# Attention and mixture-of-experts layer, one core: every loop written out, row maxima 20 steps ahead, 12 weight buffers, one buffer in the last stage

### What is the reference?

```python
q = (x @ WQ.T + bQ).reshape(b, t, 16, 16).transpose(0, 2, 1, 3)      # k and v alike
scores = jnp.einsum('bhqd,bhkd->bhqk', q, k) / 4 + rel_bias           # causal mask
out = softmax(scores) @ v                                            # then @ WO.T + bO
x = layernorm(x + out)
vals, idx = jax.lax.top_k((xf @ Wr.T).T, 128)                        # for each of 48 experts
h = gelu(einsum('ecd,esdm->ecsm', xf[idx], W1) + b1)                 # 4 slices, 256 wide
y = (einsum('ecsm,esmk->ecsk', h, W2) + b2) * softmax(vals)
x = layernorm(x + zeros.at[idx].add(y))
```

### What does the change do?

Every hardware loop of every engine becomes a Python loop, so that each round has its own instructions. The maxima move from 40 steps ahead to 20; the turning of maxima and outputs gets places by step in the group. Twelve weight buffers replace four: 3 are loaded during attention, 9 while the selection runs, and the other 36 experts in 2 transfers each instead of 5, with 2 adjacent rows of W1 in one partition (the tokens are turned with stride 2 to match). Gathers run 6 experts ahead, the copies of indices go from GpSimd to VectorE, the scaled output has 4 buffers instead of 2. The last stage loads all 8 chunks at once into one buffer of their own, with 4 adjacent rows to a partition, and ScalarE instead of VectorE applies the normalisation.

```diff
-            with pe.Fori(0, 3) as i:
-                schedule((1 + 2 * i, 1))
-                schedule((2 + 2 * i, 0))
+            for i in range(3):
+                group_pe(1 + 2 * i, 1)
+                group_pe(2 + 2 * i, 0)
...
+AHEAD = 20
+ROWS_AT = {5: (0, 2), 21: (0, 3), 25: (1, 0), 33: (1, 1)}
+OUT_AT = {1: (-1, 3), 5: (0, 0), 13: (0, 1), 25: (0, 2)}
+def max_step(t):
+    return ((t + AHEAD) // GROUP_STEPS,) + unit_of_step((t + AHEAD) % GROUP_STEPS)
+def body_steps(g):
+    return range(GROUP_STEPS - AHEAD if isinstance(g, int) and g < 0 else 0, GROUP_STEPS)
...
+                max_rows(g, p, 2)
+                store_att(g, hg, p, 0)
+                store_att(g, hg, p, 1)
                 if has_two_on:
                     sp.wait_ge(s["negmax_done"], NQB * g + NQB)
                     load_bias_q(hg + 1, p)
-                    for c in range(4):
+                max_rows(g, p, 3)
...
-            for sl in range(S):
-                sp.dma_start(w1_sb[:, n, sl, :, :],
-                             W1[bass.ds(e, 1), sl].rearrange("e (t p) m -> p (e t) m", p=P)).then_inc(w_loaded[n], 16)
+            sp.dma_start(w1_of[n][:, :, :, :], W1[e:e + 1].rearrange("e s (p t) m -> p (e s) t m", p=P)
+                         ).then_inc(w_loaded[n], 16)
...
+            for e in range(LOW, WBUF):
+                expert_load(sp, e, e)
...
-            with sp.Fori(0, E // NBUF - 1) as i:
-                for n in range(NBUF):
-                    sp.wait_ge(s["yT_ready"], NBUF * i + n + 1)
-                    expert_load(sp, NBUF * i + NBUF + n, n)
+            for k in range(E - WBUF):
+                sp.wait_ge(s["yT_ready"], k + 1 + LATER * k // (E - WBUF - 1))
+                expert_load(sp, WBUF + k, k % WBUF)
...
-            def gather(e, n):
-                nc.gpsimd.tensor_copy(idx_c[:, n, :], idx[:, bass.ds(e, 1)]).then_inc(s["idx_copied"], 1)
+            def gather(e, j):
                 hold(pool, s["idx_copied"], e + 1, s["pool_passed"])
...
-                return flat[bass.ds(c * FT * P, FT * P), :].rearrange("(v p) n -> p v n", p=P)
+                return flat[bass.ds(c * FT * P, FT * P), :].rearrange("(p v) n -> p v n", v=FT)
...
+            def fin_norm(c, pieces):
+                act.wait_ge(s["fin_shift"], c + 1)
+                for v in pieces:
+                    last = nc.scalar.activation(fin[:, c, v], fin[:, c, v], ACT.Identity, bias=fshift[:, c, v:v + 1],
+                                                scale=frstd[:, c, v:v + 1])
+                last.then_inc(s["fin_done"], 1)
```

More of the change, by code:

```diff
@@ L52 @@
 NBUF = 4
-WLOADS = S + 1
+WBUF, LOW = 12, 3
+LATER = 8
+GAHEAD = 6
+NIDX = 8
+WLOADS = 2
 PAIR = 2 * P
 PAIRS = T // PAIR
-FBUF, FT = 4, 4
+FT = 4
 CHUNKS = TILES // FT
@@ L83, in max_chunk, with unit_of_step, has_max, has_rows @@
     return (kt % 4, kt // 4) if kt < 4 * qb else (4 * qb + 3 - kt, qb)
-def ring_places(first_rows, rows, first_out, out, has_max, shift):
-    order = []
[L92 to L99, removed]
+def unit_of_step(t):
+    qb = max(q for q in range(NQB) if SCORE_STEPS[q] <= t)
+    return qb, t - SCORE_STEPS[qb]
+def max_step(t):
+    return ((t + AHEAD) // GROUP_STEPS,) + unit_of_step((t + AHEAD) % GROUP_STEPS)
+def has_max(g, t):
+    return not isinstance(g, int) or 0 <= g + max_step(t)[0] < GROUPS
+def has_rows(g, t):
+    return t in ROWS_AT and (not isinstance(g, int) or 0 <= g + ROWS_AT[t][0] < GROUPS)
+def has_out(g, t):
+    return t in OUT_AT and (not isinstance(g, int) or g + OUT_AT[t][0] >= 0)
+def body_steps(g):
+    return range(GROUP_STEPS - AHEAD if isinstance(g, int) and g < 0 else 0, GROUP_STEPS)
+def ring_places(g, shift):
+    order = []
+    for t in body_steps(g):
+        if has_max(g, t):
+            order += [(t, h) for h in range(HG)]
+        if has_rows(g, t):
+            order.append(("rows", t))
+        if g != -1 and has_out(g, t):
+            order.append(("out", t))
     return {key: ((r + shift) % 3, order[r - 3] if r >= 3 else 3 - r) for r, key in enumerate(order)}
[L103 to L106, removed]
+BEFORE = ring_places(-1, 0)
+FIRST = ring_places(0, len(BEFORE))
+STEADY = ring_places(1, 0)
+LAST = ring_places(GROUPS - 1, 0)
 assert (len(BEFORE) + len(FIRST)) % 3 == 0 and len(STEADY) % 3 == 0
@@ L192, in moe_layer @@
         x1_stored = [s["x1_stored0"], s["x1_stored1"]]
-        w_loaded = [s[f"w_loaded{n}"] for n in range(NBUF)]
+        w_loaded = [sem(f"w_loaded{w}") for w in range(WBUF)]
         gathered = [s[f"gathered{n}"] for n in range(NBUF)]
-        acc_loaded = [s[f"acc_loaded{n}"] for n in range(FBUF)]
+        acc_loaded = [sem(f"acc_loaded{c}") for c in range(CHUNKS)]
         with ExitStack() as st:
@@ L216, in moe_layer @@
             v_st = sp_("v_st", [P, 2, 4, 4, HG, 32], F32)
-        w1_sb = sb("w1_sb", [P, NBUF, S, DT, M], F32)
-        w2_sb = sb("w2_sb", [P, NBUF, S, 2 * KO], F32)
+        w1_of = [sb(f"w1_{w}", [P, S, DT, M], F32) for w in range(LOW)]
+        w2_of = [sb(f"w2_{w}", [P, S, 2 * KO], F32) for w in range(LOW)]
         with ExitStack() as st:
@@ L283, in moe_layer @@
         gate_c = sc("gate_c", [P, NBUF, 1], F32)
[L284 to L291, removed]
+        y_sb = sc("y_sb", [P, NBUF, D], F32)
+        with ExitStack() as hs:
+            sh = sb_in(hs)
+            w1_of += [sh(f"w1_{w}", [P, S, DT, M], F32) for w in range(LOW, WBUF)]
+            w2_of += [sh(f"w2_{w}", [P, S, 2 * KO], F32) for w in range(LOW, WBUF)]
+        fin = sc("fin", [P, CHUNKS, FT, D], F32)
+        fstats = sc("fstats", [P, CHUNKS, FT, 6], F32)
+        fmv = sc("fmv", [P, CHUNKS, FT, 2], F32)
+        fvar = sc("fvar", [P, CHUNKS, FT], F32)
+        fstd = sc("fstd", [P, CHUNKS, FT], F32)
+        frstd = sc("frstd", [P, CHUNKS, FT], F32)
+        fshift = sc("fshift", [P, CHUNKS, FT], F32)
         block = ctx.enter_context(nc.Block())
         def expert_load(sp, e, n):
-            for sl in range(S):
-                sp.dma_start(w1_sb[:, n, sl, :, :],
-                             W1[bass.ds(e, 1), sl].rearrange("e (t p) m -> p (e t) m", p=P)).then_inc(w_loaded[n], 16)
-            sp.dma_start(w2_sb[:, n, :, :],
-                         W2[bass.ds(e, 1)].rearrange("e s (p j) k -> p (e s) (j k)", p=P)).then_inc(w_loaded[n], 16)
+            sp.dma_start(w1_of[n][:, :, :, :], W1[e:e + 1].rearrange("e s (p t) m -> p (e s) t m", p=P)
+                         ).then_inc(w_loaded[n], 16)
+            sp.dma_start(w2_of[n][:, :, :], W2[e:e + 1].rearrange("e s (p j) k -> p (e s) (j k)", p=P)
+                         ).then_inc(w_loaded[n], 16)
         @block.sync
@@ L383, in store_pair @@
                         load_x(n + 2, u)
-            with sp.Fori(0, 2) as i:
+            for i in range(0, 2):
                 store_pair(i, 0, True)
@@ L428, in phase @@
                 next_hg = hg + p
[L429 to L442, removed]
+                if has_before:
+                    store_att(g - 1, hg - 1 + p, 1 - p, NQB - 1)
+                    if has_next:
+                        sp.wait_ge(s["pv_done"], GROUP_STEPS * g)
+                        load_bias_k(next_hg, 1 - p)
+                        load_values(next_hg, 1 - p)
+                max_rows(g, p, 2)
+                store_att(g, hg, p, 0)
+                store_att(g, hg, p, 1)
                 if has_two_on:
@@ L446, in phase @@
                     load_bias_q(hg + 1, p)
-                    for c in range(4):
+                max_rows(g, p, 3)
+                if has_next:
+                    max_rows(g + 1, 1 - p, 0)
+                store_att(g, hg, p, 2)
+                for c in range(4):
+                    if c == 2 and has_next:
+                        max_rows(g + 1, 1 - p, 1)
+                    if has_two_on:
                         sp.wait_ge(s["s_ready"], 2 * (GROUP_STEPS * g + SCORE_STEPS[3] + 4 * c + 4))
@@ L460, in _ @@
             load_values(0, 1)
[L461 to L464, removed]
+            for n in range(LOW):
                 expert_load(sp, n, n)
             phase(0, 0, 0)
-            with sp.Fori(0, 2) as i:
+            for i in range(2):
                 phase(1 + 2 * i, i, 1)
@@ L499, in _ @@
             next_tokens(1)
-            with sp.Fori(0, PAIRS - 2) as i:
+            for i in range(0, PAIRS - 2):
                 next_tokens(i + 2)
@@ L563, in _ @@
             for b in range(B):
-                with pool.Fori(0, 2) as i:
+                for i in range(0, 2):
                     for u in range(2):
@@ L599, in _ @@
                 split_max(unit)
-            with pool.Fori(NQB, NQB * GROUPS) as unit:
+            for unit in range(NQB, NQB * GROUPS):
                 split_max(unit)
@@ L611, in _ @@
             add_output_bias(0)
-            with pool.Fori(1, PAIRS) as i:
+            for i in range(1, PAIRS):
                 add_output_bias(i)
@@ L617, in _, with scatter @@
```

(210 more changed lines are left out.)

137 lines of the change are left out of this document (41 added, 96 removed).

### What did one profiled run look like?

The page is one execution under the profiler, slowest core; times in us unless marked ns, Lnnn a source line. Parts: engine busy times, 40 slices in busy tenths (PEclk is TensorE's granted clock), DMA queues, the critical chain, the costliest instruction groups (busy, mean ns, idle before and its releaser), DMA issues.

```text
span 1703.1 us, 36927 instructions
## 1 busy us (share of the span) xinstructions
PE 1431.1 (84%) x12032; PEld 672.1 (39%) x12032; DVE 1096.2 (64%) x3118; ACT 742.0 (44%) x1186; POOL 241.1 (14%) x381
## 2 busy tenths in 40 slices
PE   6888999999999899999899999897900099998980
PEld 4451133333333233333333333223700098888870
DVE  5559978778788688778678778201789822222226
ACT  2440045555556455555456556574400044444430
POOL 3332000000000000000000000001300134444440
PEclk9995589999999999999999999998955599999995
DMA  6999500311312212303203200002630069899966
GB/s 211 338 350 280 190 6 5 117 54 46 91 43 73 66 39 74 95 9 91 78 9 91 80 5 5 8 8 72 216 111 0 7 197 255 253 260 255 258 162 203
DMA packets 199015, 200.55 MB, mean 118 GB/s; under 512 B 30320, under 2 KB 188016, under 8 KB 197776
## 3 DMA queue, kind: packets, MB, share of 16 engines
q1 hardware_dynamic: 189648, 186.01, 35.5%
q0 software_dynamic: 9216, 12.59, 4.0%
HBM read 145.56 MB, written 57.14 MB: 119 GB/s over the span
## 4 chain that ended last, share of the span: by engine, by line
PE 52%; DMA 14%; DVE 14%; issue 10%; ACT 6%; POOL 2%; POOLq 0%; SPq 0%; DVEq 0%; ACTq 0%
PE banks L1188 14%; PE banks L1227 14%; PE banks L1238 13%; DMA summed<-y_sb,idx_s 13%; ACT probs L690 5%; PE banks L1202 5%; DVE dump L860 4%; DVE top_i L985 2%; DVE top_v L982 2%; DVE logits L989 2%; POOL parts L569 2%; PE banks L1322 2%; PE banks L1388 2%; DVE mpart L864 1%; PE banks L1250 1%
## 5 line engine op out<-in xcount | busy, mean ns | idle before, releaser
L690 ACT ACTIVATE probs<-banks 128x1024 f32<-128x1024 f32 (+3 forms) x640 | 538.6, 893 | 501.9 <-PE banks L1202 408.7
L860 DVE CUSTOM_DVE_ANT_0 dump<-banks,bq_sb 128x512 f32<-128x512 f32 (+3 forms) x896 | 519.5, 630 | 114.7 <-PE banks L1227 113.4
L1227 PE MATMUL banks<-K,Q 96*128 96x512 bf16 (+3 forms) x1280 | 473.1, 378 | 16.5 <-issue 9.8
L1188 PE MATMUL banks<-Q,K 99*128 99x512 bf16 (+3 forms) x1280 | 402.9, 352 | 19.4 <-ACT probs L690 15.3
L1238 PE MATMUL banks<-probs,Vs 128*32 128x512 f32 (+3 forms) x2560 | 300.3, 541 | 0.2 <-ACT probs L690 0.2
L1227 PEld LDWEIGHTS banks<-K,Q 96*128 96x128 bf16 x1280 | 125.0, 98 | 361.0 <-DVE mpart L860 199.9
L864 DVE TENSOR_REDUCE mpart<-banks 128x1 f32<-128x512 f32 (+3 forms) x384 | 190.1, 551 | 68.0 <-PE banks L1227 67.0
L1388 PE MATMUL banks<-xgT,w_sb 128*128 128x128 f32 x1536 | 198.1, 289 | 1.2 <-DVE xgT L1041 1.2
L1388 PEld LDWEIGHTS banks<-xgT,w_sb 128*128 128x128 f32 x1536 | 189.0, 200 | 10.3 <-issue 10.3
L1188 PEld LDWEIGHTS banks<-Q,K 99*128 99x128 bf16 x1280 | 119.5, 98 | 183.4 <-ACT probs L690 122.5
L749 ACT ACTIVATE hid<-banks,b_c 128x128 f32<-128x128 f32 x384 | 108.4, 372 | 129.6 <-PE banks L1388 129.4
(11 more groups left out here) (131 smaller groups left out, 1043.4 us busy)
## 6 DMA issues: line engine op xcount, KB each, us to landing
w_sb<-L_ffn_W SPq DMA_DIRECT2D x240, 256.0 KB
bq_sb<-bias_wide SPq DMA_DIRECT2D x8, 2048.0 KB, 8.8
Q<-q_split SPq DMA_DIRECT2D x32, 384.0 KB, 3.7
K<-k_split SPq DMA_DIRECT2D x32, 384.0 KB, 4.6
v_groups<-v_st SPq DMA_DIRECT2D x8, 1024.0 KB, 5.9
Vs<-v_groups SPq DMA_DIRECT2D x8, 1024.0 KB, 5.3
q_split<-parts SPq DMA_DIRECT2D x16, 384.0 KB, 4.3
k_split<-parts SPq DMA_DIRECT2D x16, 384.0 KB, 3.5
```

The costliest lines, as they stand in the source:

```text
L690: nc.scalar.activation(probs[:, kt % 2, half, :, q0:QB], ps[:, 2 * half:2 * half + 2, q0:QB], ACT.Exp).then_inc(s["exp_done"], 1)
L860: V.tensor_tensor_reduce(out=dump[:, place, 0:width], in0=bank[:, 0:width], in1=bq_sb[:, p, h, col:col + width][:, ::-1], scale=1.0, scala ...
L1188: last = mm(ps[:, h, q0:QB], lhsT=Ks[p][0:ROWS + MROWS, h, kt * P:(kt + 1) * P], rhs=Qs[p][0:ROWS + MROWS, h, qb * QB + q0:(qb + 1) * QB], ...
L1227: mm(ring_bank(g - 1, (qb, kt, h))[:, 0:(hi - lo) * P], lhsT=Qs[p][0:ROWS, h, i * P:(i + 1) * P], rhs=Ks[p][0:ROWS, h, lo * P:hi * P], sta ...
```

### How long did it take before?

| stretch, us | what runs |
|---|---|
| 0 to 132 | projection, splitting, stores; DMA share 1.02 from 45 to 155 |
| 132 to 222 | maxima of group 0 alone; the first exponential is in the stretch from 222 |
| 222 to 1171 | groups 0 to 7 (the last begins at about 1074) |
| 1171 to 1240 | first normalisation, routing scores |
| 1240 to 1352 | top-128 selection, VectorE busy 110.27 us of 112 |
| 1352 to 1668.5 | 48 experts |
| 1668.5 to 1703 | last normalisation |
| whole span | 1703.1 us (this execution took 1704.93 us) |
| TensorE, VectorE, ScalarE, GpSimd busy | 84%, 64%, 44%, 14% |

### What was expected?

The prediction took TensorE as the limit in the attention, VectorE for the maxima alone, and the scatter chain as holding back the experts. Sum: 1703.6 - 42 - 25 - 5 - 6 = 1626 us; forecast 1624 us, between 1596 and 1652.

### Did it help?

The edit saved 2.8% of the run time.

The changed kernel takes 1656.41 us, the median of 4 runs (1652.05 to 1664.43), beside 1705.62 us for the kernel before (4 runs, 1703.35 to 1708.39). The ratio is 0.9716, with a 95% interval from 0.9674 to 0.9758: 2.8% faster, 49 us. The profiled executions have spans of 1703.1 and 1653.3 us.

The account below looks back on a forecast made before the run.

Parts of the forecast that it names:

- The last stage: Final 34.5 us moving 8.4 MB: loads issued at once and work shared with ScalarE were to give 5 us.
- The experts: Expert stage: 36 instead of 44 experts load beside the work, 5.5 us an expert against about 6.0, 25 us less.
- TensorE's pace: End of the expert stage: 5.43 us from one expert to the next, against about 6.0 over 48 scatters.
- The maxima alone at the start: Attention start, 132.4 to 222 us at VectorE's pace: half goes with 20 steps of lead, some 45 us.
- The last group's 20 steps: Last attention group, 97 us without maxima against 124 in a pair: takes up 20 steps of them, about 13 us.
- The gaps between rounds of the attention's hardware loop: Three-round attention loop: two issue gaps of 4.8 us vanish, 10 us.
- straight code, fetched all along: Written-out loops: with the fourth block's stall, 12 us or more every group, above 1710 us; slower given 3%.
- the strongest way to the other side: Attention: code fetching and fourth block's maxima behind a 2 MB load both stall every group, above 1710 us; slower 3%.
- The attention as a whole: Whole attention, shorter lead and vanished gaps against the fuller last group: gives back 42 us.
- The projection and the first normalisation: Gaps between rounds in these two stages may give 6 us.

### Why was the prediction right in its direction and wrong in its size?

The prediction was 1624 us (1596 to 1652), faster; the kernel takes 1656.41 us. It was to gain 79 us and gains 49. (Its terms add up to 1626, 2 us from the forecast, without a reason given.)

**The main cause of the measured gain** is twofold, and each part was run. Writing out the loops alone takes the kernel before from 1703.74 to 1673.13 us, 30 us: 22 in the attention and 8.5 in the experts. Putting the lead of the maxima back to 40 steps in the changed kernel takes it from 1656.41 to 1680.99 us, 25 us (the first exponential is then back at 221.2 us, from 178.5). The last stage adds 8 us by the traces (34.6 to 26.4 us). Against these stands a loss that the change brought itself: W1, the first weight matrix of an expert, comes in one transfer of 1 MB. With four transfers of 256 KB, and nothing else altered, the changed kernel takes 1637.42 us, 19 us less.

**The experts: 25 us were expected, 2 us were lost. This step failed.** The prediction reasoned that fewer bytes beside the work let the scatter-adds of the outputs go faster, until an expert takes nearly TensorE's pace, 5.43 us. The bytes did fall (47 MB instead of 58), the scatters did not get faster: 6.06 us from one to the next on average before, 6.10 after. Each scatter waits for the one before it, 4.4 us when nothing else moves, and weight traffic adds to that: by lines laid through the intervals, 1.37 us per MB before the change, 1.78 after, and 1.31 in the changed kernel with four transfers. With 1 KB packets but still one transfer the stage stays at 317 us, with two transfers it is 308, with four 301, with no loads at all 284. So what a load costs the scatters goes with the length of a transfer, and the packet size hardly matters. What failed is the assumption that the new way of loading costs the scatters no more per byte than the old one. Of the 15 us that the stage did gain with four transfers (316 to 301), 8.5 come with the written-out loops alone; the remaining 6.5 are for the 12 buffers, the index copies and the deeper gathers and outputs together, which were not run apart. TensorE's pace was taken rightly as the floor: with no loads an expert takes 5.38 us on average. With four transfers TensorE's work is half of the stage's chain of waits, with one transfer 11.5%.

The Trainium skill, "DMA: Bandwidth & Descriptors", section "Queues, rings and completion order", says that each DMA engine takes turns between the queues that have work, a packet at a time, and drains such a packet, which there is a group of descriptors, from one queue before it turns to the next. That a longer transfer offers longer stretches of that kind would fit 301, 308 and 318 us for 256 KB, 512 KB and 1 MB. No run here shows the turns themselves, nor tells a longer stretch from the pauses that separate issues put between the pieces (SyncE needs about 0.5 us for each).

**The maxima alone at the start: 45 us less were expected, 43.5 were measured.** The stretch from the first maximum to the first exponential ran from 132.4 to 222.9 us and now runs from 131.5 to 178.5 us. **The last group's 20 steps: 13 us more were expected, 11 were measured.** From its first exponential to the end of its last the eighth group takes 106.6 us, and 95.7 with the lead of 40 steps.

**The gaps between rounds of the attention's hardware loop: 10 us were expected, 22 came.** This term was mis-sized. The chain of waits shows 4.80 and 4.96 us of standstill, and the prediction counted these alone. But in the 6 us after each the mean granted clock was 0.63 and 0.50, so for most of that time 1.2 GHz, and the two groups that hold a gap took 126.8 and 127.0 us instead of 118.9, 8 us each. Another 6 us were lost in small pieces in other groups; their cause stays open. With the loops written out the attention took 926.6 us instead of 948.5, at a clock of 1.00 throughout. The Trainium skill, "Runtime: NRT & Kernel Launch", section "Instruction fetch mechanics", says that a taken branch whose target is outside the fetched window has to wait for the fetch; this trace agrees as far as it can, with 4.80 and 4.96 us before the first matmul of a round, and at most 0.74 us of idle time of TensorE anywhere in the attention once the loops are written out. That the gap is a fetch, no run shows. The prediction's worry that straight code, fetched all along, would cost as much as it gains did not come true: the written-out loops alone are those 30 us.

**A cost that was not in the sum: the groups with the shorter lead are dearer.** A full group takes 120.4 to 121.1 us with 20 steps of lead and 118.9 with 40, both with written-out loops; over the first seven groups it is 12.6 us more than with nothing but the loops written out. TensorE's idle time in a group is 3.7 us instead of 1.9, with the same work. The full-width maxima now stand beside other steps of the scores than before; that this is what makes TensorE wait is an inference, not a run. The wait that the prediction named as the strongest way to the other side (the fourth block's maxima queued behind a 2 MB load at step 24) is little of it: from the exponentials of step 20 to those of step 24 it is 9.3 us with the shorter lead and 9.1 with the longer, and 10.0 in the two groups that take 121.0 and 121.1 us.

**The attention as a whole: 42 us were expected, and 42 came.** The last exponential ends 42.8 us earlier, 0.9 of them from before the first maximum. This is luck, right only as a sum: the gaps gave 12 us more than the prediction had, and the dearer groups took about as much away.

**The rest.** The last stage gave 8 us instead of 5, and moved 318 GB/s instead of 243; the loads at once, the rows to a partition and ScalarE's share of the work were not run apart. The projection and the first normalisation gave 2 us instead of 6. Of these the loops gave less than 1 us: with only the loops written out the first exponential came at 222.2 us instead of 222.9, and the first normalisation took 68.8 us instead of 68.6. That the projection's loops stood in the shadow of its DMA, whose share is 1.02 before the change, is an inference. The terms measured in these runs add up to about the whole: 30 for the loops, 25 for the lead, 8 for the last stage and 6.5 for the rest of the experts, less 19 for the one transfer, are some 50 us against the 49 measured.

### What carries over to other kernels?

A bulk load that runs beside a chain of small transfers that wait for one another may be better issued in several pieces (here four of 256 KB instead of one of 1 MB, 19 us less); look at how long the small transfers take, not at the DMA's busy share, which fell here while the chain got no faster. Price a standstill of TensorE by the clock behind it as well: read the granted clock of the few microseconds after the gap (here 4.9 us of standstill went with 8 us of time). And when a stage that only one engine can feed (here the maxima ahead of the first scores) runs alone, halving the lead saves half of it, but ask what the work will stand beside afterwards.

### What did the runs show that was not expected?

The same 1.28 MB of weights an expert cost the stage 17 us in four transfers and 34 us in one, by the stages of 284.4, 301.0 and 318.1 us. And two standstills of 4.80 and 4.96 us in a loop of three rounds went with 16 us in the two groups that hold them, of the 22 us that the attention gained without the loops.
